# Norm guard on GpSimd, table steps reordered, zero matmuls left out

### What does this kernel compute?

```python
x = x + _L0_conv_ref(_gn(x), Wp, bp, Wm, bm, alpha, beta)
x = x + _L1_conv_ref(_gn(x), w1, w2)        # x * gate per channel

# _L0_conv_ref
y = jnp.einsum('nchw,dc->ndhw', x, Wp) + bp[None, :, None, None]
...
nx = x_point / jnp.maximum(jnp.linalg.norm(x_point, axis=2, keepdims=True), 1e-12)
nc = c_point / jnp.maximum(jnp.linalg.norm(c_point, axis=2, keepdims=True), 1e-12)
sim = jnp.einsum('mlc,msc->mls', nx, nc)
sim = jax.nn.sigmoid(alpha * sim + beta)
max_v = sim.max(axis=2)
max_i = sim.argmax(axis=2)
...
agg = cat_c.at[idx].add(mv[:, None] * cat_x)
agg = agg[:, :-1] / agg[:, -1:]
disp = mv[:, None] * agg[idx]
...
out = jnp.einsum('nchw,dc->ndhw', disp, Wm) + bm[None, :, None, None]
```

### What does the change do?

The guard of the norms moves from VectorE to the end of GpSimd's step, and the projection waits for the sum instead of the guard. ScalarE copies a region's totals at the head of its step (after `dh` and `mvx`), and VectorE's wait for that copy moves to the same step. GpSimd makes the table's lower parts ahead of `dl`. The two matmuls with zeros that opened and closed a region's accumulation are left out; the first and last matmuls with data carry the flags.

```diff
--- before.py
+++ after.py
@@ -135,7 +135,6 @@
         lnn = sb("lnn", [P, TILES * HEADS])
         zarg = sb("zarg", [P, 2, TILES * HEADS])
         ez = sb("ez", [P, 2, TILES * HEADS])
-        zero = sb("zero", [P, 1, P], BF16)
 
         mvp = sb("mvp", [P, 2, P], BF16)
         mvt = sb("mvt", [P, PAIRS, P], BF16)
@@ -713,7 +712,10 @@
             centres_low(0)
 
             for i in range(STEPS):
-                G0, G2, G3, JD = i, i - 2, i - 3, i - GATHER - 1
+                G0, G1, G2, G3, JD = i, i - 1, i - 2, i - 3, i - GATHER - 1
+                R = (i - 20) // GROUPS
+                if (i - 20) % GROUPS == 0 and 0 <= R < 4 * N:
+                    table_rest(R)
                 if on(JD):
                     pool.wait_ge(s_dh, upto(JD))
                     pool.wait_ge(s_o, upto(before(JD)))
@@ -726,9 +728,6 @@
                     pool.wait_ge(s_r1, upto(G3))
                     pool.tensor_tensor(vals[:, REST2], vals[:, REST1], vtop[:, REST1],
                                        ALU.subtract).then_inc(s_v3, 1)
-                R = (i - 20) // GROUPS
-                if (i - 20) % GROUPS == 0 and 0 <= R < 4 * N:
-                    table_rest(R)
                 for n, b in scale_at(i):
                     u = n * BANDS + b
                     pool.wait_ge(s_ab, upto(n))
@@ -783,6 +782,9 @@
                     pool.wait_ge(s_mp, upto(G2 - 1))
                     pool.tensor_tensor(vals[:, REST1], vals[:, whole(G2)], vtop[:, whole(G2)],
                                        ALU.subtract).then_inc(s_r1, 1)
+                if on(G1):
+                    pool.wait_ge(s_n2s, upto(G1))
+                    pool.tensor_scalar(rnorm[:, :], norm2[:, :], NORM2_MIN, None, ALU.max).then_inc(s_nc, 1)
 
 
         @block.scalar
@@ -902,6 +904,9 @@
                         act.wait_ge(s_agg, upto(NG - 1))
                     spread, _, _, _, _, x_bank = weighted_set(JX)
                     nc.scalar.activation(spread, x_bank[:, :], ACT.Copy).then_inc(s_mx, 1)
+                R = (i - 19) // GROUPS
+                if (i - 19) % GROUPS == 0 and 0 <= R < 4 * N:
+                    hold_totals(R)
                 for n, c in units_at(i - 1):
                     square_chunk(n, c)
                 if on(G2):
@@ -923,9 +928,6 @@
                     op.then_inc(s_sq, 1)
                 if i % PER == 0 and PER <= i < NG:
                     weights_high(i // PER, 0)
-                R = (i - 19) // GROUPS
-                if (i - 19) % GROUPS == 0 and 0 <= R < 4 * N:
-                    hold_totals(R)
                 if i % PER == 1 and PER < i < NG:
                     act.wait_ge(s_v, upto(i - 2))
                     weights_high(i // PER, 1)
@@ -1009,7 +1011,6 @@
             V.memset(ch[:, :, :, :].bitcast(F32), 0.0)
             V.memset(cl[:, :, :, :].bitcast(F32), 0.0)
             V.memset(tab[:, :, :, :, :, :], 0.0)
-            V.memset(zero[:, :, :], 0.0)
             V.memset(ones[:, :], 1.0)
             V.memset(cen[:, :, :, :], 0.0)
             V.memset(small[:, :], 1.0)
@@ -1078,8 +1079,8 @@
                 if on(G2):
                     dve.wait_ge(s_rk, upto(G2))
                     dve.wait_ge(s_rn, upto(G2))
-                    if (i - 20) % GROUPS == 0 and i >= 20:
-                        dve.wait_ge(s_tread, upto((i - 20) // GROUPS))
+                    if (i - 19) % GROUPS == 0 and i >= 19:
+                        dve.wait_ge(s_tread, upto((i - 19) // GROUPS))
                     V.tensor_tensor(zarg[:, G2 % 2], rank[:, :, :].rearrange("p t h -> p (t h)"), r_ps[G2 % 2],
                                     ALU.mult).then_inc(s_z, 1)
                 if on(G2):
@@ -1144,10 +1145,9 @@
                                     ALU.mult).then_inc(s_d, 1)
                 if on(G1):
                     dve.wait_ge(s_n2, upto(G1))
+                    dve.wait_ge(s_nc, upto(G1 - 1))
                     V.tensor_reduce(norm2[:, :], n_ps[:, :].rearrange("p (a c) -> p a c", c=CH), axis=AX.X,
                                     op=ALU.add).then_inc(s_n2s, 1)
-                    dve.wait_ge(s_n2s, upto(G1))
-                    V.tensor_scalar(rnorm[:, :], norm2[:, :], NORM2_MIN, None, ALU.max).then_inc(s_nc, 1)
                 if on(J3) and J3 % GROUPS == GROUPS - 1:
                     dve.wait_ge(s_bn, upto(J3))
                     region_statistics(J3 // PER, J3 // GROUPS % 4)
@@ -1273,7 +1273,7 @@
                 if on(G1):
                     b = G1 % 2
                     pe.wait_ge(s_xl, upto(G1))
-                    pe.wait_ge(s_nc, upto(G1 - 1))
+                    pe.wait_ge(s_n2s, upto(G1 - 1))
                     if G1 % PER == 0:
                         pe.wait_ge(s_wpl, upto(2 * (G1 // PER)))
                     for m in range(M):
@@ -1324,9 +1324,8 @@
                     pe.wait_ge(s_z, upto(min(G3 + 1, NG - 1)))
                     if G3 % GROUPS == 0:
                         pe.wait_ge(s_tread, upto(G3 // GROUPS - 1))
-                        mm(a_ps, zero[:, 0], zero[:, :, 0:AGG].broadcast_to([P, KT, AGG]), start=True, stop=False,
-                           skip_group_check=True)
                     pe.wait_ge(s_v3, upto(G3))
+                    first, last = G3 % GROUPS == 0, G3 % GROUPS == GROUPS - 1
                     for t in range(TILES):
                         for kt in range(KT):
                             for j in range(2):
@@ -1334,10 +1333,8 @@
                                 op = mm(a_ps[64 * j:64 * j + 64, kt].rearrange("p (q c) -> p q c", q=PARTS),
                                         hot[:, G3 % 2, t, h * CENTRES:(h + 1) * CENTRES],
                                         vtop[:, parts(G3), t, h, :],
-                                        start=False, stop=False, skip_group_check=True)
-                    if G3 % GROUPS == GROUPS - 1:
-                        op = mm(a_ps, zero[:, 0], zero[:, :, 0:AGG].broadcast_to([P, KT, AGG]), start=False,
-                                stop=True, skip_group_check=True)
+                                        start=first and t == 0 and kt == 0, stop=last and t == TILES - 1,
+                                        skip_group_check=True)
                     op.then_inc(s_agg, 1)
                 if on(JX):
                     q, e = JX // 2, JX % 2
```

### Where does the old version spend its time?

How to read it: one execution, slowest core, us unless ns; L and a number is a source line. 1 busy time by engine, 2 the same in 40 slices (tenths; PEclk the granted TensorE clock), 3 DMA queues, 4 the chain that set the end, 5 groups by cost and what they waited for, 6 DMA issues and landing times.

```text
span 4552.0 us, 131916 instructions
## 1 busy us (share of the span) xinstructions
PE 4150.9 (91%) x45648; PEld 3907.1 (86%) x45648; DVE 3975.9 (87%) x8406; ACT 2714.6 (60%) x8331; POOL 3103.7 (68%) x3525
## 2 busy tenths in 40 slices
PE   2788999999999999999999999999999999999982
PEld 1788889998899988899999898999888999989981
DVE  5887899998999989998999989999899988888872
ACT  5655566666666666666666666666666665555542
POOL 2455666677777777777777767777777777777762
PEclk9999999999999999999999999999999999999996
DMA  5554455587888978989999878888789986667668
GB/s 186 126 126 118 122 129 138 148 199 176 194 199 197 192 182 192 197 195 191 191 195 197 197 180 192 200 200 199 176 191 200 196 182 156 163 156 165 157 154 266
DMA packets 1865906, 810.31 MB, mean 178 GB/s; under 512 B 1670288, under 2 KB 1670688, under 8 KB 1865248
## 3 DMA queue, kind: packets, MB, share of 16 engines
q1 hardware_dynamic: 1865248, 801.86, 76.5%
HBM read 398.82 MB, written 260.05 MB: 145 GB/s over the span
## 4 chain that ended last, share of the span: by engine, by line
PE 67%; issue 7%; POOL 7%; DVE 6%; POOLq 4%; SPq 3%; DMA 3%; ACT 3%; ACTq 0%; DVEq 0%
PE bank L1187 47%; PE bank L1319 7%; PE bank L1365 5%; PE bank L1334 3%; PE bank L1355 2%; POOL vals L727 2%; DVE norm L1147 2%; POOLq L622 2%; POOL vals L784 1%; DVE rnorm L1150 1%; POOL dl L723 1%; DMA chunk<-x 1%; DMA out<-fin 1%; SPq L414 1%; POOL tab L624 1%
## 5 line engine op out<-in xcount | busy, mean ns | idle before, releaser
L723 POOL TENSOR_TENSOR dl<-dsq,dh 128x512 fp32r<-128x512 f32 x503 | 649.5, 1291 | 694.0 <-ACT dh L897 694.0
L983 ACT ACTIVATE lnn<-rnorm 128x16 f32<-128x16 f32 x512 | 110.8, 216 | 1466.8 <-DVE rnorm L1150 1466.8
L774 POOL TENSOR_TENSOR xl<-xr,xh 128x512 fp32r<-128x512 f32 x512 | 656.2, 1282 | 359.0 <-ACT xh L936 348.0
L1076 DVE TENSOR_REDUCE rank<-bank 128x8 f32<-128x512 f32 x1024 | 654.0, 677 | 15.4 <-PE bank L1187 14.8
L1090 DVE TENSOR_TENSOR hot<-bank,rank 128x512 bf16<-128x512 f32 x1024 | 656.4, 683 | 1.3 <-issue 1.3
L1187 PE MATMUL bank<-xh,wph 128*128 128x256 f32 x2048 | 587.5, 287 | 54.0 <-DVE rnorm L1150 38.7
L1187 PE MATMUL bank<-ch,yh 128*128 128x256 f32 x2048 | 629.2, 307 | 0.0
L1187 PE MATMUL bank<-wph,xh 128*128 128x256 f32 x2048 | 605.2, 295 | 6.0 <-ACT mvx L904 4.9
L784 POOL TENSOR_TENSOR vals<-vals 128x528 f32<-128x528 f32 x512 | 547.5, 1069 | 58.6 <-PE bank L1334 21.3
L1187 PE MATMUL bank<-cl,yh 128*128 128x256 f32 x2048 | 580.6, 283 | 0.0
L1187 PE MATMUL bank<-ch,yl 128*128 128x256 f32 x2048 | 579.7, 283 | 0.0
(11 more groups left out here) (203 smaller groups left out, 12758.2 us busy)
## 6 DMA issues: line engine op xcount, KB each, us to landing
xr<-x SPq DMA_DIRECT2D x1024, 128.0 KB, 2.6
mixed<-xr SPq DMA_DIRECT2D x480, 256.0 KB, 2.8
chunk<-x SPq DMA_DIRECT2D x448, 256.0 KB, 4.1
fin<-mixed SPq DMA_DIRECT2D x448, 256.0 KB, 3.9
out<-fin SPq DMA_DIRECT2D x896, 128.0 KB, 3.2
xr<-x SPq DMA_DIRECT2D x64, 256.0 KB, 6.6
hot_t<-hot SPq DMA_TRANSPOSE x1024, 3.1
out<-hot_t SPq DMA_DIRECT2D x18, 512.0 KB, 5.8
```

What stands on the lines that cost most here:

```text
L723: pool.tensor_tensor(d_low[:, :, :], d_all[:, :, :], d_high[:, :, :].bitcast(F32), ALU.subtract).then_inc(s_dl, 1)
L774: pool.tensor_tensor(xl[:, G0 % 2], xr[:, G0 % SLOTS], xh[:, G0 % 2].bitcast(F32), ALU.subtract).then_inc(s_xl, 1)
L1076: op = V.tensor_reduce(rank[:, t], sims[t], axis=AX.X, op=ALU.max)
```

### How fast was the old version?

| engine | busy us | share of the span |
|---|---|---|
| TensorE | 4150.9 | 91% |
| VectorE | 3975.9 | 87% |
| GpSimd | 3103.7 | 68% |
| ScalarE | 2714.6 | 60% |

### Did it help?

The edit cost 0.76% of the run time.

The changed kernel takes 4584.65 us (median of four runs, 4578.39 to 4588.02) beside 4548.22 us of the kernel before on the same chip: a ratio of 1.0076, with a 95% interval of 1.0058 to 1.0093. It is slower by 0.8%, where 0.9% faster was predicted. The profiled span grew from 4552.0 to 4580.1 us, at a granted TensorE clock of 0.985 against 0.981.

A forecast was written before the change was run, and what follows sets the result against it. TensorE was taken to bound ordinary steps, GpSimd two steps around each of 32 tables. There 0.9 us from an earlier gather and 0.3 us from a zero matmul make 1.2 us, 38 us in all: 4508 us, range 4472 to 4545.

The forecast's parts named there:

- in ordinary steps TensorE sets the pace: Ordinary steps: the chain of waits runs along TensorE's matmuls from step to step, at about 8 us each.
- The guard's own time was taken as off the path: Other steps: the guard leaves VectorE, which waits for the transposes anyway, so its 180 us are mostly not a gain.
- The table steps: Two steps in 16, where GpSimd makes a region's table: 1.2 us sooner, 32 times, 38 us together.
- GpSimd's 1.26 us wait for the totals: First table step: with ScalarE's copy at the head of its step, GpSimd's wait of 1.26 us should vanish.
- the table ready ahead of the gather: GpSimd: the table's rest, 2.6 us, stands ahead of `dl`, so the gather no longer waits for the table.
- the mixing waiting for `dl` instead: TensorE: the mixing matmuls ahead of the gather wait for `dl` (1.29 us) and take about 1.4 us.
- 0.3 us off for the guard: First table step on GpSimd: the guard adds some 0.3 us, by the 0.23 us of a four-element instruction.
- the gather's earlier start: End of the table steps: the gather starts near 2015.8 instead of 2016.73, 0.9 us sooner.
- 1.03: GpSimd in the table steps: 1.03 us of the values' rest leaves the path; mixing takes back more.
- The way to slower that the prediction named: Guard 0.2 us later in 512 steps, reaching the mixing through logarithm and `dh`: about 4600 us; chance of slower 0.10.
- The matmuls with zeros: TensorE: two of 0.34 us each, one in a step that TensorE bounds, called 0.3 us, 32 times.
- the projection's wait: Projecting after the sum instead of the guard can give a few us of the 38.7 us it waits.

### Why was the prediction wrong?

**The main cause.** The change made the kernel slower because the guard's move to GpSimd delays the logarithm, in a loop that already set the pace of nearly every ordinary step (ordinary: all but the three in 16, here called table steps, around the making of a region's table). The loop is: sum of the norms on VectorE, guard, logarithm, exponential, `dh` (the high part of the mixing's input) and `mvx` (the copy of the spread similarities) on ScalarE, then TensorE's value matmuls and the rest of its step up to the transposes, then the next sum. With the guard put back on VectorE and the rest of the change kept, the kernel took 4490.26 us, 94 us less than the changed kernel's 4584.65 and 1.3% less than the kernel before. With the guard's move alone it took 4678.67 us, 128 us more than the 4551.13 of the kernel before beside it. What else was changed is a gain of some 61 us; the guard on top of it costs 94. The guard also makes GpSimd's own step 0.24 us longer, and no run separates that from the later logarithm; that the loop counts by itself is shown by the kernel without a guard, whose GpSimd work is that of the one with the guard put back: 4416.59 us, 74 less.

Most of that cost is the guard's place in GpSimd's program order. Compared step by step, the trace of the changed kernel is 90 us longer than that with the guard put back, and 83 of these lie in the 177 of 511 steps in which the guard began more than 0.15 us after the sum's end, because GpSimd had other instructions to do first. In the other 334 steps, where only the slower instruction and the second change of engine count, the sum is 8 us, though their logarithm comes some 0.13 us later as well; why so little of that is left in the sum was not taken apart.

**The step that failed: "in ordinary steps TensorE sets the pace".** This was read from the chain of waits, in which the ordinary steps were TensorE matmuls one after the other, and it put the guard's move at nothing in these steps. But a matmul's record lasts 0.28 us while the next starts 0.11 to 0.12 us after it, so a wait of 0.14 us between two groups leaves no gap between the records and hardly shows as a wait (for `mvx` 4.9 us in 14 waits, in all 512 steps of the kernel before). Starts set side by side show it: from 1500 to 2679 us, in 121 of 141 steps of the kernel before, the value matmuls began within 0.2 us of the end of ScalarE's copy `mvx`, nearly all of them 0.14 us behind it, and the median start of the first one lay 0.25 us after that of the projection's last matmul (0.38 in the changed kernel, 0.115 with no guard). At the other end of the loop the sum stood waiting for the transposes in 402 of 512 steps. The dose shows it too. With the rest of the change in place, the median ordinary step took 7.64 us with no guard (maximum left out), 7.77 with the guard on VectorE, 7.89 with the guard on GpSimd and 8.13 with two guard instructions there; the kernels took 4417, 4490, 4585 and 4698 us. TensorE's own floor lies at 7.64 us or below, so the loop was longer than TensorE's work by at least 0.13 us in the median step.

**The guard's own time was taken as off the path.** The prediction argued that the guard leaves VectorE, which waits for the transposes anyway, and that this is therefore mostly not a gain. Right for VectorE's busy time, and beside the point: the cost is the time from the end of the sum to the start of the logarithm. The median went from 0.24 to 0.37 us (0.24 us instruction instead of 0.17, and a second change of engine), the mean from 0.42 to 0.69 us, because GpSimd executes its step in program order and the guard stands last in it. Where an image's own work makes GpSimd's step longer, six steps of each image, that work now delays the logarithm: 46 of the 67 us that the ordinary steps lost between the traces before and after lie there.

**The table steps: right in kind, near in sum by luck.** The prediction expected 1.2 us for each of 32 regions, 38 us: GpSimd's 1.26 us wait for the totals gone, the table ready ahead of the gather, the mixing waiting for `dl` instead, and 0.3 us off for the guard. (The terms that it names for the gather's earlier start, 1.26 - 0.3 + 1.03 - 1.4 us, add up to 0.6 and not to its 0.9, which makes 0.9 us a region, 29 us.) The traces show 33 us. The timeline of the changed kernel in such a step (start us, us, engine, line, operation) has each piece of it:

```profile
2011.10 0.68 DVE L1149 TENSOR_REDUCE norm<-bank 128x16 f32<-128x512 f32 x1
...
2012.44 1.07 POOL L783 TENSOR_TENSOR vals<-vals 128x528 f32<-128x528 f32 x1
...
2013.60 0.25 POOL L787 TENSOR_SCALAR rnorm<-norm 128x16 f32<-128x16 f32 x1
2013.88 0.22 ACT L985 ACTIVATE lnn<-rnorm 128x16 f32<-128x16 f32 x1 [5.28 <-POOL rnorm L787]
...
2015.62 0.36 PE L1187 MATMUL bank<-wph,xh 128*128 128x256 f32 x1 [1.39 <-ACT mvx L906]
...
2016.64 1.27 POOL L725 TENSOR_TENSOR dl<-dsq,dh 128x512 fp32r<-128x512 f32 x1 [0.22 <-issue]
...
2017.97 0.39 PE L1187 MATMUL bank<-dh,wmh 128*128 128x256 f32 x1 [0.73 <-POOL dl L725]
```

The mixing does wait for `dl` (0.73 us here, 36.9 us in all). What was not seen is the other wait: the sum ends at 2011.78, the guard has to let `xl` and the values' rest go first and starts at 2013.60, and the value matmuls stand 1.39 us for it. With the guard put back on VectorE the same steps gained 61 us, so the guard's move gave back 28 us there, nearly half of what the reordering was worth. Per region that is 1.9 us gained where the prediction had 1.5 without the guard, and 0.9 us for the guard where it had 0.3: two misses that nearly cancel.

**The way to slower that the prediction named came to pass, by another road.** It priced the guard 0.2 us later in 512 steps, on its way through the logarithm and `dh` to the mixing, at about 4600 us, and gave slower a chance of 0.10. That is about 100 us for the guard; putting it back took 94 us off, by the traces 63 in ordinary steps and 28 in table steps. The size was met partly by luck: the logarithm came 0.13 us later in the median step and not 0.2, and the rest came where GpSimd's other work stood ahead of the guard. It reached TensorE through `mvx` and the value matmuls, which stand ahead of the mixing: TensorE's waits for `mvx` went from 4.9 to 125.6 us, those for `dl` from 12.8 to 36.9. The slack that had been read for `dl` was not the slack of that copy.

**The matmuls with zeros and the projection's wait.** Each was priced at a few us to 10 us and was not tried by itself. With the guard put back on VectorE, the interval in which the second zero matmul had stood went from 8.11 to 7.82 us in the mean of 32, which is the size foreseen (0.3 us); the other changes were in that kernel too, so this is not shown to be the matmul alone. The projection's 38.7 us of waits for the guard are gone in the changed kernel; what that is worth by itself stays open.

### What carries over to other kernels?

Before an instruction is moved to an engine with time to spare, look at what stands ahead of it there: a short instruction at the end of an in-order engine's step takes over the delay of everything before it, and here that was most of the cost. Then follow what waits for its result until it comes round to the instruction again, and set the starts side by side. If a consumer starts the same short time behind its producer in nearly every step (0.14 us here), and later after its own predecessor than it needs to (0.25 us instead of 0.115), the loop is closed, however busy TensorE looks. In the changed kernel, whose loop was closed, a second guard of 0.24 us cost 0.22 us in each of 512 steps. To learn whether a step is bound by work or by a loop, double the suspected small instruction, and leave it out.

### What did the runs show of the hardware that was not expected?

VectorE's guard, 128x16 from SBUF to SBUF, took 0.17 to 0.2 us in 359 of 512 steps of the kernel before, but 0.76 us in the mean in the other 153, with 1.31 us at most. All of these 153 started while a GpSimd instruction ran, and ended 0.03 us (median and nine of ten) after the end of one, and none of the 512 ended while the GpSimd instruction that it had started under still ran: it waited for GpSimd. The Trainium skill, page "SBUF — State Buffer", section "SBUF: two separate sides", states that VectorE and GpSimd share a port pair as an exclusive lock: a VectorE instruction in a mode that uses both of its port pairs, or with two inputs in SBUF, and a GpSimd instruction exclude each other, and whichever starts first holds it for the whole instruction while the other blocks. The 153 ends agree; that the guard, which has one input, ran in such a mode is shown by no run. This wait went away with the guard's move, and the kernel was still slower, since in program order on GpSimd the guard waits for the same instructions and more. The skill's page "Perfetto Trace Analysis", section "Optimizing Scalar/DVE Operations", warns that moving work between VectorE and GpSimd might not help, because of this shared port; here moving did not help, but for another reason: with the guard's move alone the kernel took 128 us more, and of the 133 us between the two traces 111 lie in the 171 steps where the guard stood behind GpSimd's other instructions.
